# Head of the last narrow stage placed beside the last gated batch; wide products spread over four PSUM banks; a new order of the feed-forward's output quarters

**Profile.** One profiled execution on the slowest core, in us unless ns is written; L12 is line 12 of the kernel. 1 busy time (PEld: TensorE's weight loads), 2 busy tenths in 40 slices (PEclk: granted clock), 3 DMA queues, 4 the chain that ended last, 5 costly groups with the idle time before them and its releaser, 6 DMA issues.

```text
span 3392.3 us, 39112 instructions
## 1 busy us (share of the span) xinstructions
PE 3226.7 (95%) x15478; PEld 1461.7 (43%) x15478; DVE 1737.1 (51%) x2568; ACT 1482.4 (44%) x1983; POOL 805.2 (24%) x620
## 2 busy tenths in 40 slices
PE   7999999999999999999999999999998999989997
PEld 3334344443434343444554344444443555643443
DVE  2645445454555555552223676777772222656664
ACT  3544444445454444441111555666662112326664
POOL 2535445444444444542000000000000000000000
PEclk9999999999999999999999999999999999989999
DMA  3000000000110000000000000000002001000000
GB/s 111 21 16 17 19 16 20 22 16 13 37 39 22 16 19 16 16 26 20 1 0 30 1 1 1 30 11 6 1 22 64 1 0 32 1 5 6 13 9 16
DMA packets 37285, 62.32 MB, mean 18 GB/s; under 512 B 7025, under 2 KB 24945, under 8 KB 36209
## 3 DMA queue, kind: packets, MB, share of 16 engines
q1 hardware_dynamic: 37104, 59.82, 5.9%
HBM read 57.19 MB, written 2.62 MB: 18 GB/s over the span
## 4 chain that ended last, share of the span: by engine, by line
PE 87%; ACT 6%; DVE 5%; issue 2%; POOL 0%; DMA 0%; ACTq 0%; DVEq 0%; POOLq 0%
PE bank L561 8%; PE bank L477 8%; PE bank L1555 8%; PE bank L1092 7%; PE bank L703 5%; PE bank L348 5%; PE bank L639 5%; PE bank L1025 4%; PE bank L1217 3%; PE bank L675 3%; PE bank L642 3%; PE bank L1242 2%; PE bank L1145 2%; PE bank L499 2%; DVE heads L1050 2%; PE bank L1560 2%
## 5 line engine op out<-in xcount | busy, mean ns | idle before, releaser
L510 DVE TENSOR_REDUCE heads<-bank 128x2 f32<-128x1024 f32 x320 | 392.3, 1226 | 658.5 <-PE bank L499 658.5
L1050 DVE TENSOR_REDUCE heads<-bank 128x1 f32<-128x512 f32 x960 | 597.9, 682 | 236.0 <-PE bank L1038 235.1
L547 POOL TENSOR_TENSOR heads<-heads,probs 128x1024 f32<-128x1024 f32 x160 | 389.2, 2433 | 12.5
L533 ACT ACTIVATE probs<-bank 128x1024 f32<-128x1024 f32 x320 | 327.7, 1024 | 129.7 <-PE bank L486 129.4
L543 POOL TENSOR_TENSOR heads<-probs 128x1024 f32<-128x1024 f32 x80 | 191.1, 2389 | 767.0 <-ACT probs L533 767.0
L477 PE MATMUL bank<-heads 64*128 64x512 f32 x1280 | 335.7, 602 | 0.1
L1025 PE MATMUL bank<-heads 32*128 32x512 f32 x1920 | 295.1, 625 | 25.2 <-ACT weights L1063 10.3
L561 PE MATMUL bank<-probs,values 128*64 128x512 f32 x1280 | 292.3, 598 | 8.9 <-ACT heads L650 4.4
L1555 PE MATMUL bank<-hT,weights 128*128 128x512 f32 x640 | 288.7, 601 | 5.6 <-DVE ysum L364 4.1
L1063 ACT ACTIVATE weights<-bank 128x1024 f32<-128x1024 f32 x236 | 228.7, 1021 | 93.5 <-PE bank L1025 91.4
L1038 PE MATMUL bank<-heads 32*128 32x512 bf16 x960 | 213.6, 386 | 27.0 <-DVE heads L1050 7.6
(11 more groups left out here) (205 smaller groups left out, 4765.4 us busy)
## 6 DMA issues: line engine op xcount, KB each, us to landing
heads<-in_wqk SPq DMA_DIRECT2D x40, 320.0 KB, 2.9
heads<-in_wqk SPq DMA_DIRECT2D x40, 256.0 KB, 2.6
weights<-in_L_xattn_w_ff SPq DMA_DIRECT2D x3, 1600.0 KB, 7.3
weights<-in_L_xattn_ff_w SPq DMA_DIRECT2D x3, 1600.0 KB, 7.4
ctx_in<-in_ctx SPq DMA_DIRECT2D x12, 384.0 KB, 3.6
weights<-in_L_xattn_qkv_q SPq DMA_DIRECT2D x2, 1632.0 KB, 7.6
weights<-in_L_xattn_wo SPq DMA_DIRECT2D x2, 1600.0 KB, 11.5
x_res<-in_x SPq DMA_DIRECT2D x4, 640.0 KB, 12.7
```

What stands on the lines that cost most here:

```text
L510: nc.vector.tensor_reduce(v["negm"][:, U % 2, qb, :].rearrange("p (g k) -> p g k", g=2)[:, :, 0], M.ROWS[:, :, :], AX.X, ALU.max, negate=T ...
L533: nc.scalar.activation(v["probs"][:, kb, :, :], M.COLS[kb % 2][:, :, :], ACT.Exp, scale=float(r.work[n][0].prm["dh"]) ** -0.5).then_inc(r. ...
L547: nc.gpsimd.tensor_tensor(ps, ps, pr[:, k, :, :], ALU.add).then_inc(r.sem("part"), 1)
L1050: nc.vector.tensor_reduce(v["negm"][:, tile, qb, 32 * h + at:32 * h + at + 1], r.bank_of(item, m)[:, :], AX.X, ALU.max, negate=True).then_ ...
```

**Old kernel.**

| | us |
|---|---|
| time before, median of 3 runs (lowest to highest) | 3395.97 (3394.31 to 3396.9) |
| the profiled execution's own time | 3394.05 |
| its span in the trace | 3392.3 |
| TensorE busy (share of the span) | 3226.7 (95%) |
| VectorE busy | 1737.1 (51%) |
| ScalarE busy | 1482.4 (44%) |
| GpSimd busy | 805.2 (24%) |
| TensorE share of the chain of waits that ended last | 87% |

**Computes.**

```python
# L0: heads of 64 columns (the "wide" stages), 20 heads; L1: the same block with heads of 16 ("narrow")
def block(x, ctx):
    x = attention(layer_norm(x), layer_norm(x), wq, wk, wv, wo, bo) + x     # 512 x 512 scores per head
    x = attention(layer_norm(x), ctx, wq2, wk2, wv2, wo2, bo2) + x
    h = layer_norm(x) @ w1 + b1
    a, gate = h[..., :1280], h[..., 1280:]
    return (a * gelu(gate)) @ w2 + b2 + x
# L2 ("gated"): two attentions to 16 context tokens each, mixed by a gate per batch, heads of 16, + x
# L3: attention(x, ctx) with 20 heads of 16 and no norm, + x       (the "last narrow stage")
```

**Modification.** Three things. (1) The wide products choose their bank by name among four banks (6, 7, 4, 5) in place of two in rotation; the last two are the row products' banks, so such a product waits until the row maxima of its step are taken, and the first row product of a pair waits until the products of the step before it have left these banks. (2) The output quarters of the feed-forward are written to banks 0, 2, 1, 3 in that order, the first tile of the next batch waits for two quarters in place of three, and the outputs start one `OT` tile sooner. (3) The steps of round -1 of the last narrow stage are issued between the turns of the last gated batch; some of the gated stage's buffers move so that they don't overlap, and its outputs of the last batch use banks 2 and 3. The row products of that head alternate between banks 0 and 1.

```diff
+        QUARTER = (0, 2, 1, 3)
         def out_pe(pe, s, b):
-            pe.wait_ge(s.sem("ot"), after(b, NF, NF))
+            pe.wait_ge(s.sem("ot"), after(b, NF, NF - 1))
             for t in range(TB):
                 for c in range(NF):
-                    last = nc.tensor.matmul(M.bank[t][:, 0:D], ...)
+                    if t == 0 and c == NF - 1:
+                        pe.wait_ge(s.sem("ot"), after(b, NF, NF))
+                    last = nc.tensor.matmul(M.bank[QUARTER[t]][:, 0:D], ...)
...
         # ff_pe, tile j of the next batch
                     elif b > s.first:
-                        pe.wait_ge(s.sem("ysum"), after(b, TB, j - 1))
+                        pe.wait_ge(s.sem("ysum"), b * TB - 2 + 2 * j)
...
         # WideRun
+            def choose(self, name, n, u):
+                if name[0:2] in ("V0", "V1", "V2"):
+                    return {"V0": (2, 1), "V1": (3, 2), "V2": (2, 3)}[name[0:2]][int(name[3]) % 2]
+                if name[0:4] == "negm":
+                    return 3 if u in (2, 3, 4, 5) else 2 if u == 6 else 0
+                if name[0:3] == "mix":
+                    return 1 if u < 2 else 0
+                if name[0:3] == "den":
+                    return 0 if u < 2 else 1
+                if name[0] == "y":
+                    return 2
+                return {"Q": 0, "K": 1, "T0": 2, "T1": 3, "T2": 1, "C0": 2, "C1": 3}[...]
+            def wait_free(self, pe, item, n):
+                Turns.wait_free(self, pe, item, n)
+                if self.place[item, n][0] >= 2:
+                    self.wait(pe, "max", min(4 * (self.period[item, n] + 2), 40 * self.N))
+            def wait_rows(self, pe, U):
+                for bank in (2, 3):
+                    self.wait(pe, f"free{bank}", self.upto[U - 2][bank] if U - 2 in self.upto else 0)
         # w_rows_pe
             if qb == 0:
                 r.wait(pe, "cast", 2 * U + 2)
+                r.wait_rows(pe, U)
...
+        class GuestRun(Run):
+            def choose(self, name, n, i):
+                if n >= 0:
+                    return Run.choose(self, name, n, i)
+                if name[0:3] == "row":
+                    return 4 + int(name[7]) % 2
+                return 2 + sum(bank < 4 for bank, _ in self.place.values()) % 2
...
+        MEET_FRONT = {12: (0, 5), 13: (5, 7), 14: (8, 9), 15: (11, 13), 16: (15, 16), 17: (17, 18)}
+        MEET_BACK = {13: (7, 8), 14: (9, 11), 15: (13, 15), 16: (16, 17), 17: (18, 20)}
         def gated_pe(pe, r):
...
+                    if g in MEET_FRONT:
+                        narrow_steps_pe(pe, r.guest, -1, *MEET_FRONT[g])
                     if 0 <= g - 2 < 4 * r.N:
                         g_y_pe(pe, r, g - 2)
+                    if g == 15:
+                        r.wait(pe, "sub", 16)
+                    if g in MEET_BACK:
+                        narrow_steps_pe(pe, r.guest, -1, *MEET_BACK[g])
...
-        runs = {0: WideRun("r0", stages[0:2], M.XB, 10, then=stages[2]), ...
-                7: Run("r7", stages[7:8], M.NX, 20)}
+        runs = {0: WideRun("r0", stages[0:2], [M.bank[6], M.bank[7], M.bank[4], M.bank[5]], 10, then=stages[2]), ...
+                7: GuestRun("r7", stages[7:8], M.bank[4:8] + M.bank[0:2], 20, led=True)}
```

More of the change, by code:

```diff
@@ L250, in program @@
              ("VT", 3 * P, "p (c k) -> p c k", dict(c=3)), ("wg", 2, *one), ("sc", 4, *one), ("wgb", 2 * P, "p (c k) -> p c k", dict(c=2)),
[L251 to L254, removed]
+             ("heads8", 8, *one), ("sev", B, *one), ("shift", B, *one),
+             *[(name, 2 * B, "p (b k) -> p b k", dict(b=B)) for name in ("arg", "ge")], ("W", 3 * 640, "p (c k) -> p c k", dict(c=3)))
+        take(M.heads[:, 9216:10752], ("bo", D, *one), ("gate", 2 * B, "p (b k) -> p b k", dict(b=B)))
+        take(M.values[:, 0:1600], ("O", 5 * D, "p (c f) -> p c f", dict(c=5)))
+        take(M.values[:, 3200:5200], ("Kbd", 640, *one), ("Vbd", 640, *one))
         take(M.mixed, ("hT", 2 * 3 * N, "p (s c n) -> p s c n", dict(s=2, c=3)), ("S", 2 * 640, "p (s k) -> p s k", dict(s=2)), ("PT", 640, *one),
@@ L257, in program @@
         take(M.probs[:, 0, 0, :], ("fac", 40, *one), ("gfac", 40, *one))
-        G["W"] = [G["W"][:, k, :, :] for k in range(2)]
-        G["O"] = [G["O"][:, k, :, :] for k in range(2)]
+        G["W"] = [G["W"], M.weights[:, 8512:10432].rearrange("p (c k) -> p c k", c=3)]
+        G["O"] = [G["O"], M.weights[:, 6464:8064].rearrange("p (c f) -> p c f", c=5)]
         GS = M.pair[0].rearrange("p b k -> p (b k)")
@@ L344, in out_pe @@
             v, joined = V[s.name], s.follow if b + 1 == s.first + B else None
-            pe.wait_ge(s.sem("ot"), after(b, NF, NF))
+            pe.wait_ge(s.sem("ot"), after(b, NF, NF - 1))
             for t in range(TB):
                 for c in range(NF):
-                    last = nc.tensor.matmul(M.bank[t][:, 0:D], v["OT"][c][:, t * P:t * P + P], v["wo"][:, c, :], start=c == 0, stop=c == NF - 1)
+                    if t == 0 and c == NF - 1:
+                        pe.wait_ge(s.sem("ot"), after(b, NF, NF))
+                    last = nc.tensor.matmul(M.bank[QUARTER[t]][:, 0:D], v["OT"][c][:, t * P:t * P + P], v["wo"][:, c, :], start=c == 0, stop=c == NF - 1)
                     if joined and c == 4:
@@ L363, in out_dve @@
                 dve.wait_ge(s.sem("y"), after(b, TB, t + 1))
-                nc.vector.tensor_tensor(M.ysum[:, t % 2, :], M.bank[t][:, 0:D], M.bo_row[:, :], ALU.add).then_inc(s.sem("ysum"), 1)
+                nc.vector.tensor_tensor(M.ysum[:, t % 2, :], M.bank[QUARTER[t]][:, 0:D], M.bo_row[:, :], ALU.add).then_inc(s.sem("ysum"), 1)
                 dve.wait_ge(s.sem("ysum"), after(b, TB, t + 1))
@@ L380, in __init__ @@
                 self.sems, self.name, self.banks = {}, name, banks
-                self.place = {}
+                self.place, self.period, self.upto = {}, {}, {}
                 count = [0] * len(banks)
@@ L385, in __init__ @@
                         for item in self.step_items(n, i):
-                            bank = len(self.place) % len(banks)
+                            bank = self.choose(item[0], n, i)
                             self.place[item] = (bank, count[bank])
+                            self.period[item] = steps * n + i
                             count[bank] += 1
+                        self.upto[steps * n + i] = tuple(count)
+                self.count = count
+            def choose(self, name, n, i):
+                return len(self.place) % 4
             def sem(self, what):
@@ L467, in step_items @@
                 return items
+            def choose(self, name, n, u):
[9 more added lines that the diff above has]
+                    return 2
+                return {"Q": 0, "K": 1, "T0": 2, "T1": 3, "T2": 1, "C0": 2, "C1": 3}[name if name[0] in "TC" else name[0]]
+            def wait_free(self, pe, item, n):
[5 more added lines that the diff above has]
+                    self.wait(pe, f"free{bank}", self.upto[U - 2][bank] if U - 2 in self.upto else 0)
         def w_scores(pe, r, n, u, kb):
@@ L1021, in cols_pe @@
                 r.wait_out(pe, f"negm{u}", n)
+            if n == 0 and i == 0:
+                for h in (2, 3):
+                    r.wait_out(pe, f"row1_1_{h}", 0)
             for g in heads:
@@ L1445, in narrow_steps_dve @@
                 u, kb = i // 4, i % 4
-                if n == -1 and i == 0:
+                if n == -1 and i == 14:
                     r.wait(dve, "negm_zero", 1)
@@ L1654, in program, with choose @@
         class GatedRun(Turns):
+            def choose(self, name, n, i):
+                return 2 + i % 2 if n + 1 >= self.N else Turns.choose(self, name, n, i)
             def step_items(self, n, i):
@@ L1911, in gated_pe @@
                         g_setup_pe(pe, r, n + 1, SETUP[i][0])
+                    if g == 12:
+                        for k in range(2):
+                            r.wait(pe, f"free{k}", r.count[k])
+                    if g in MEET_FRONT:
+                        narrow_steps_pe(pe, r.guest, -1, *MEET_FRONT[g])
                     if 0 <= g - 2 < 4 * r.N:
                         g_y_pe(pe, r, g - 2)
+                    if g == 15:
+                        r.wait(pe, "sub", 16)
+                    if g in MEET_BACK:
+                        narrow_steps_pe(pe, r.guest, -1, *MEET_BACK[g])
                     if new:
@@ L1939, in gated_act @@
                         g_setup_act(act, r, n + 1, SETUP[i][2])
+                    for meet in (MEET_FRONT, MEET_BACK):
+                        if g in meet:
+                            narrow_steps_act(act, r.guest, -1, *meet[g])
         def gated_dve(dve, r):
@@ L1962, in gated_dve @@
                         g_block_dve(dve, r, n + 1, "V")
+                    if g in MEET_FRONT:
+                        narrow_steps_dve(dve, r.guest, -1, *MEET_FRONT[g])
                     if 0 <= g - 2 < 4 * r.N:
                         g_y_dve(dve, r, g - 2)
```

(9 more changed lines are left out.)

**Predicted.** TensorE was taken to bound all three places, the gain being its idle time and slow clock there. Savings of 27 + 3 + 14 = 44 us took 3396 to 3352 us, range 3336 to 3370.

**Outcome.** Change in run time: -1.6%.

| | before | after |
|---|---|---|
| median of the runs, us (lowest to highest) | 3395.97 (3394.31 to 3396.9) | 3342.1 (3336.72 to 3344.96) |
| ratio, 95% interval | | 0.984 (0.9823 to 0.9857) |
| profiled execution: time, span | 3394.05, 3392.3 | 3342.82, 3340.9 |
| TensorE busy | 3226.7 | 3214.7 |
| VectorE, ScalarE, GpSimd busy | 1737.1, 1482.4, 805.2 | 1736.8, 1480.8, 805.0 |

The kernel is 53.9 us faster. The forecast was 3352 with a range of 3336 to 3370. A kernel's time is the median of its executions at the normal clock; of the kernel with the head alone (experiment 1) one execution, the one that was traced, ran at a granted clock of 0.555 and took 5430.41 us, so it is not in that kernel's median and no trace of that kernel is read.

A forecast was written before the change was run, and what follows sets the result against it.

The forecast's parts named there:

- The value products' waits for a free bank: Wide stages: first value products wait 15.6 + 12.1 = 27.7 us for evictions from two shared banks; four banks remove this.
- The wide stages' net gain: Wide stages: four banks save 27 us net, between 17 and 36, after some waits come back at row products.
- The feed-forward's first tile: Feed-forward: its first tile waits 4.1 us for a third output quarter; needing two saves 3 us.
- The moved head: Last stage's head beside gated turns: 36 us becomes about 24, saving 12, plus about 2 of the gated tail's waits.
- The strongest way to the other side: Row products starting 80 pairs each wait 0.7 us for evictions: 56 us lost, near 3408 us; chance of slower 0.04.

The follow-up runs named there:

- experiment 1: The changed kernel with the head of the last narrow stage again run by itself after the gated stage: 3334.56 us, ratio 0.9822.

**Why the prediction came out right, with two of its terms wrong.**

The main cause of the 53.9 us is the spreading of the wide stages' products over four PSUM banks in place of two. With that part alone the kernel took 3336.81 us against 3393.79 in the runs beside it, and in the trace of the whole change the wide stages got 52.8 us shorter. That the total fell near the forecast is luck: two terms were far off, with opposite signs.

- **The value products' waits for a free bank, 27.7 us by the list of waits.** Right. In the changed kernel those waits are gone, and the stretches that hold them, from the query product of one pair of heads to that of the next, are 26.8 us shorter. With only the value products moved, 15.7 us of the waits went and those stretches got 16.0 us shorter: one us of gain for one us of listed wait.
- **The wide stages' net gain, 27 us between 17 and 36.** This step failed: the term was 52.8 us. The prediction expected part of the gain to come back where row products now wait for their banks to be evicted. Little did there: that wait went from 2.9 to 3.3 us, with 1.4 us beside it that no releaser explains. The mixes now wait 6.9 us in five places, for ScalarE to evict the negated maxima from the bank that both use; they had waited 4.4 us in twelve places. And it took the list of waits for the whole of the lost time. The list fell by 32.8 us and the stretch by 52.8. The rest were some 220 pauses of up to 0.3 us: 4.3 us of them were idle time too short for the list, and 15.65 us the trace counts as busy time of the same 6540 matmuls, because a matmul's end is modelled. They are seen in full only by holding start against start. That they are waits for a bank too rests on one kernel: with only the value products moved and the others left in two banks, the stretches without value waits gave 5.2 us, against 26.2 with every product spread. The Trainium skill, Perfetto Trace Analysis, section "Tensor Engine Instruction (MATMUL, LD_WEIGHTS)", says that the profiler estimates a matmul's end and doesn't observe it; this trace agrees, as one group of 20 matmuls is 5.65 us long before and 5.55 after, while the median length of one of them is given as 432 ns in both.
- **The feed-forward's first tile, 3 us.** Right about in size, though the reading of the wait was off by one: the tile had waited for all four output quarters of the batch before it, not for a third. Its 4.1 us of waits are gone. The first feed-forward, from its first tile to its last group of outputs, went from 310.9 to 308.2 us. It is 308.2 in all four traced kernels with the new order and 310.9 to 311.9 in the three without. The stretch that holds the second went from 301.3 to 299.7 (299.7 or less in the four, 301.3 in the three), so the part gave about 4.3 us here. Between two timed kernels it was worth 2.3 us, which is within their scatter.
- **The moved head, 14 us saved.** This step failed: the stretch that holds the head, from the first scores of the last gated batch to the first scores of the last stage, grew from 70.4 to 74.8 us and the part behind it from 348.8 to 352.7, about 8 us lost. With the head run by itself again, and the rest of the change kept, the kernel took 3334.56 us, about 6 us less than the changed kernel by the ratios, where the forecast needed 3356; the two intervals overlap, so the loss isn't settled by times, but a saving of 14 is ruled out. The prediction priced the new waits at 5 us and took it that the clock would hold. The waits came to 11.5 us: 8.1 us of row products waiting for VectorE's maxima through two banks, and 3.2 us of the first query product. That one waits for ScalarE's eviction of the turned context, which stands behind an exponential that three memsets on VectorE (3.6 us) had held up; moved to GpSimd, they cost no wait, the query product took 2.82 us in place of 4.37, and the stretch fell by 3.2 us. And the clock did not hold: granted 0.88 over the stretch, 0.50 (1.2 GHz) at its end, as TensorE stopped again and again, for up to 1.5 us, between short row products. Before, it had been 0.84. So the moved head ran about as slowly as it had alone, and made gated products slow that had been at full clock (2.86 us became 4.55).
- **That these two are the head's limits was shown.** With the maxima over 64 of 512 keys the stretch was 63.3 us at a clock of 0.97, with the memsets moved as well 58.4 us at 1.00, and the kernel 3320.44 us. Those 12 us under the 70.4 of before are most of the 14 forecast. But it asks for maxima that leave out seven eighths of the keys; what a schedule with whole maxima could have of it was not tried.
- **The strongest way to the other side**, 0.7 us of new wait in each of 80 pairs, did not occur: by the list of waits it was 0.4 us in total, or 1.8 with the part that has no releaser.

The two errors are 26 us too little for the banks and 22 us too much for the head. The feed-forwards and first narrow stages together gave 6.8 us where 3 were forecast: 4.3 us in the feed-forwards' stretches, as said, and 2.4 us in the first two narrow stages, whose work did not change. These took 717.1 us before and 714.7 after, and 714.6 to 717.7 in the other traced kernels, with the old quarter order too, at granted clocks of 0.981 to 0.986; the shorter times go with the higher clock, so those 2.4 us go with the place of the clock's dips and not with the order.

**What to carry to other kernels.**

Where an engine is busy nearly throughout and its products share few banks, price a spreading of the banks by start-to-start distances of the same instructions, beside a place without such a wait; the list of waits is only a lower bound (33 us listed, 53 us gained here). Before work is moved beside other work to keep TensorE's clock up, ask which engine feeds it there and through how many buffers: this head stopped every few products for VectorE, kept the slow clock in both places where it stood, and spread it to its neighbours. Initialisations on a loaded engine inside an interleaved section hold up what queues behind them (3.2 us here); put them on an idle engine.

**What the runs showed of the hardware that had not been expected.**

- TensorE's granted clock fell with no pause above 1.4 us in the 15 us ahead of it. From 2970 to 2980 us the clock was 1.00 with 7.4 us of busy time in 10, with row products that waited 0.8 to 1.4 us; then from 2980 to 2990 it was 0.50 while TensorE was busy for 9.2 of 10. With the memsets moved, and so no wait in the stretch above 1.4 us, the mean clock was 0.85. With the row products' waits cut to 0.9 us at most it was 0.97, although the 3.2 us wait was still there, and with that one gone as well 1.00. The Trainium skill, TensorE: Matmul & The Clock Gate, section "A second HAM failure mode: psum-queue depth-cycling", tells of a kernel whose small idle times between groups of matmuls as it cycled through PSUM banks made the clock go back and forth; this trace agrees, with a clock of 0.69, 1.00 and 0.50 in the three slices of 10 us from 2960 us on.
- With the head's row maxima shortened, 3.4 us less of listed wait made 11.5 us less time, because the clock came back: the waits' own length was under a third of what they cost. For the value products of the wide stages, at full clock, it was one to one.
- The part behind the moved head was longer where the clock was low at its start: over its first 20 us the granted clock was 0.78 after the change and 0.97 before, and the part took 352.7 and 348.8 us. With both limits taken away the clock there was 1.00 and the part took 348.3 us. The start isn't all of it: with only the wide stages' banks changed the clock there was 0.97 and the part took 351.4 us, as the clock over its last 50 us was 0.86, against 0.93 before.
